# First loads in quarters, K tiles a chunk at a time, Wv ahead of x, and sixteen idle products of the identity

### What does this kernel compute?

```python
q = (Q @ Wq.T + bq).reshape(B, Sq, N_HEADS, HEAD_DIM).transpose(0, 2, 1, 3)
k = (K @ Wk.T + bk).reshape(B, Sk, N_HEADS, HEAD_DIM).transpose(0, 2, 1, 3)
v = (V @ Wv.T + bv).reshape(B, Sk, N_HEADS, HEAD_DIM).transpose(0, 2, 1, 3)
scores = jnp.einsum('bhqd,bhkd->bhqk', q, k) / jnp.sqrt(jnp.asarray(HEAD_DIM, q.dtype))
attn = jax.nn.softmax(scores + mask, axis=-1)
out = jnp.einsum('bhqk,bhkd->bhqd', attn, v)
...
x = x + _L0_xattn_ref(_layernorm(x, axis=-1), ctx_1024, ctx_1024, mask_1x1xSxS2_ff0, ...)
x = x + _L0_attn_ref(_layernorm(x, axis=-1), ...)
x = x + _L0_ffn_ref(_layernorm(x, axis=-1), ...)
```

### What does the change do?

Wk and the first context are loaded and split in three parts (chunk 0, chunk 1, chunks 2 and 3), and Wv is loaded ahead of x. The four K tiles of the first pair have a bank each; chunk 0 of all four is done first, then chunk 1, then chunks 2 and 3 of each tile. ScalarE splits Wv ahead of emptying the K banks, and VectorE makes Wv's low part ahead of the statistics of x. TensorE starts with sixteen products of the identity with itself, whose result nobody reads.

```diff
-        in_halves = (slice(0, CT // 2), slice(CT // 2, CT))
+        in_parts = (slice(0, 1), slice(1, 2), slice(2, CT))
+        PARTS = len(in_parts)
...
+        first_k_bank = (pj[0], pj[1], sc[0], sc[1])
...
-            for i, half in enumerate((slice(0, CT * D // 2), slice(CT * D // 2, CT * D))):
-                eng.dma_start(raw[:, 1, half], io["wk"][:, half]).then_inc(wk_in[i], 16)
-                eng.dma_start(p_flat[:, half], io["ctx"][0][:, half]).then_inc(ctx_in[0] if i else ctx0_in, 16)
-            eng.dma_start(x_nat[:, 0:4, :], io["x"][:, 0:4, :]).then_inc(x_in[0], 16)
+            for i, cs in enumerate(in_parts):
+                part = slice(cs.start * D, cs.stop * D)
+                eng.dma_start(raw[:, 1, part], io["wk"][:, part]).then_inc(wk_in[i], 16)
+                eng.dma_start(p_flat[:, part], io["ctx"][0][:, part]).then_inc(ctx0_in[i], 16)
+            eng.dma_start(m_flat[:, 0:CT * D], io["wv"]).then_inc(wv_in, 16)
             eng.dma_start(bq[:, :], io["bq"]).then_inc(bias_in, 16)
             eng.dma_start(bk[:, :], io["bk"]).then_inc(bias_in, 16)
-            eng.dma_start(m_flat[:, 0:CT * D], io["wv"]).then_inc(wv_in, 16)
+            eng.dma_start(x_nat[:, 0:4, :], io["x"][:, 0:4, :]).then_inc(x_in[0], 16)
...
+            def first_k(g, c):
+                mm = three(eng, first_k_bank[g][:, :], wk_hi[:, c, g * P:(g + 1) * P], wk_lo[:, c, g * P:(g + 1) * P],
+                           c_hi[0][:, c, :], c_lo[0][:, c, :], c == 0, c == CT - 1)
+                if c == CT - 1:
+                    mm.then_inc(kv_done, 1)
...
             def v_tile(n, p, t):
-                if isinstance(n, int) and n == 0 and t == 0:
-                    eng.wait_ge(wv_lo_made, CT)
+                start = isinstance(n, int) and n == 0
                 if t < 2:
-                    eng.wait_ge(k_out, 4 * n + 3 + t)
+                    eng.wait_ge(k_out, t + 1 if start else 4 * n + 3 + t)
                 else:
                     eng.wait_ge(v_out, 4 * n + t - 1)
                 for c in range(CT):
+                    if start and t == 0:
+                        eng.wait_ge(wv_lo_made, c + 1)
...
+            def idle(n):
+
+                eng.wait_ge(ident_made, 1)
+                for _ in range(n):
+                    eng.matmul(po[:, 0:P], ident[:, :], ident[:, :], start=True, stop=True)
+
             def first_pair():
+                idle(16)
+                for c in range(2):
+                    eng.wait_ge(wk_lo_made, c + 1)
+                    eng.wait_ge(ctx0_lo, c + 1)
+                    for g in range(CT):
+                        first_k(g, c)
+                eng.wait_ge(wk_lo_made, PARTS)
+                eng.wait_ge(ctx_lo, 1)
                 for g in range(CT):
-                    k_tile(0, 0, g)
+                    for c in range(2, CT):
+                        first_k(g, c)
                 v_tile(0, 0, 0)
...
+                eng.wait_ge(wv_in, 16)
+                for c in range(CT):
+                    split_hi(wv_hi[:, c, :].rearrange("p (r g d) -> p r g d", r=4, g=CT), wv_by_tile(c)).then_inc(wv_hi_made, 1)
                 eng.wait_ge(bias_in, 2 * 16)
                 k_evac(0, 0)
                 k_evac(0, 1)
-                eng.wait_ge(wv_in, 16)
-                for c in range(CT):
-                    split_hi(wv_hi[:, c, :].rearrange("p (r g d) -> p r g d", r=4, g=CT), wv_by_tile(c)).then_inc(wv_hi_made, 1)
                 k_evac(0, 2)
...
-                layer_norm_stats(0)
-                eng.wait_ge(wv_hi_made, CT)
                 for c in range(CT):
+                    eng.wait_ge(wv_hi_made, c + 1)
                     split_lo(wv_lo[:, c, :].rearrange("p (r g d) -> p r g d", r=4, g=CT), wv_by_tile(c),
                              wv_hi[:, c, :].rearrange("p (r g d) -> p r g d", r=4, g=CT)).then_inc(wv_lo_made, 1)
+                layer_norm_stats(0)
```

More of the change, by code:

```diff
@@ L155, in cross_attention @@
                              "t_lo_made"))
-        ctx0_in, ctx0_hi, ctx0_lo = sem("ctx0_in"), sem("ctx0_hi"), sem("ctx0_lo")
+        first_in, ctx0_hi, ctx0_lo = sem("first_in"), sem("ctx0_hi"), sem("ctx0_lo")
         x_in = [sem(f"x_in{i}") for i in range(2)]
@@ L166, in cross_attention @@
         k_tail, qb_made, wo_in = sem("k_tail"), sem("qb_made"), sem("wo_in")
+        wk_in, ctx0_in = [*wk_in, ctx_in[1]], [first_in, wo_in, ctx_in[0]]
         wk_raw = raw[:, 1, :].rearrange("p (c n) -> p c n", c=CT)
-        in_halves = (slice(0, CT // 2), slice(CT // 2, CT))
+        in_parts = (slice(0, 1), slice(1, 2), slice(2, CT))
+        PARTS = len(in_parts)
         def wv_by_tile(c):
@@ L202, in _ @@
                 eng.dma_start(mask[h * S:(h + 1) * S, :], io["mask"]).then_inc(small_in, 16)
-            eng.wait_ge(wk_lo_made, 2)
+            eng.wait_ge(wk_lo_made, PARTS)
             eng.dma_start(raw[:, 1, :], io["ctx"][1]).then_inc(ctx_in[1], 16)
@@ L296, in tails @@
                 for i, (hi, lo) in enumerate(((wk_hi, wk_lo), (wv_hi, wv_lo))):
+                    eng.wait_ge(k_out, 3 + i)
                     for c in range(CT):
@@ L308, in tail_transposes @@
                 mm.then_inc(tailT_done, 1)
+            def first_k(g, c):
[3 more added lines that the diff above has]
+                    mm.then_inc(kv_done, 1)
             def k_tile(n, p, g):
-                start = isinstance(n, int) and n == 0
-                if g == 0 and not start:
+                if g == 0:
                     eng.wait_ge(ctx_lo, n + 1)
@@ L320, in k_tile @@
                 for c in range(CT):
[L321 to L326, removed]
                     mm = three(eng, pj[g % 2][:, :], wk_hi[:, c, g * P:(g + 1) * P], wk_lo[:, c, g * P:(g + 1) * P],
@@ L473, in ctx_split @@
             def ctx_split(n, p, i):
-                eng.wait_ge(ctx_in[p], 16 * (i + 1))
+                eng.wait_ge(ctx_in[p], 16 * (i + 1 + p))
                 need(eng, kv_done, 8 * (n - 1))
@@ L482, in weight_split @@
                 if i == 0:
-                    eng.wait_ge(wo_in, 4 * 16)
+                    eng.wait_ge(wo_in, (1 + 4) * 16)
                 else:
@@ L492, in k_evac @@
                     need(eng, s_done, 8 * n)
-                eng.activation(K[:, g, :, 0:SM], pj[g % 2][:, :].rearrange("p (j n) -> p j n", j=2),
+                bank = first_k_bank[g] if isinstance(n, int) and n == 0 else pj[g % 2]
+                eng.activation(K[:, g, :, 0:SM], bank[:, :].rearrange("p (j n) -> p j n", j=2),
                                ACT.Identity, bias=bk[:, g:g + 1]).then_inc(k_out, 1)
@@ L517, in first_pair @@
             def first_pair():
-                for i, cs in enumerate(in_halves):
+                for i, cs in enumerate(in_parts):
                     eng.wait_ge(wk_in[i], 16)
                     split_hi(wk_hi[:, cs, :], wk_raw[:, cs, :]).then_inc(wk_hi_made, 1)
-                    eng.wait_ge(ctx_in[0] if i else ctx0_in, 16)
-                    split_hi(c_hi[0][:, cs, :], ctx0_raw[:, cs, :]).then_inc(ctx_hi if i else ctx0_hi, 1)
+                    eng.wait_ge(ctx0_in[i], 16)
+                    split_hi(c_hi[0][:, cs, :], ctx0_raw[:, cs, :]).then_inc(ctx_hi if i == PARTS - 1 else ctx0_hi, 1)
+                eng.wait_ge(wv_in, 16)
+                for c in range(CT):
+                    split_hi(wv_hi[:, c, :].rearrange("p (r g d) -> p r g d", r=4, g=CT), wv_by_tile(c)).then_inc(wv_hi_made, 1)
                 eng.wait_ge(bias_in, 2 * 16)
@@ L689, in first_pair @@
             def first_pair():
-                for i, cs in enumerate(in_halves):
+                for i, cs in enumerate(in_parts):
+                    last = i == PARTS - 1
                     eng.wait_ge(wk_hi_made, i + 1)
                     split_lo(wk_lo[:, cs, :], wk_raw[:, cs, :], wk_hi[:, cs, :]).then_inc(wk_lo_made, 1)
-                    eng.wait_ge(ctx_hi if i else ctx0_hi, 1)
-                    split_lo(c_lo[0][:, cs, :], ctx0_raw[:, cs, :], c_hi[0][:, cs, :]).then_inc(ctx_lo if i else ctx0_lo, 1)
-                layer_norm_stats(0)
-                eng.wait_ge(wv_hi_made, CT)
+                    eng.wait_ge(ctx_hi if last else ctx0_hi, 1 if last else i + 1)
+                    split_lo(c_lo[0][:, cs, :], ctx0_raw[:, cs, :], c_hi[0][:, cs, :]).then_inc(ctx_lo if last else ctx0_lo, 1)
                 for c in range(CT):
+                    eng.wait_ge(wv_hi_made, c + 1)
                     split_lo(wv_lo[:, c, :].rearrange("p (r g d) -> p r g d", r=4, g=CT), wv_by_tile(c),
                              wv_hi[:, c, :].rearrange("p (r g d) -> p r g d", r=4, g=CT)).then_inc(wv_lo_made, 1)
+                layer_norm_stats(0)
                 z_make(0)
```

### What does the profiler show before the change?

The page is one execution under the profiler, slowest core; times in us unless marked ns, Lnnn a source line. Parts: engine busy times, 40 slices in busy tenths (PEclk is TensorE's granted clock), DMA queues, the critical chain, the costliest instruction groups (busy, mean ns, idle before and its releaser), DMA issues. The chain is left out here.

```text
span 739.7 us, 20554 instructions
## 1 busy us (share of the span) xinstructions
PE 703.6 (95%) x8142; PEld 545.6 (74%) x8142; DVE 375.4 (51%) x994; ACT 340.0 (46%) x743; POOL 199.4 (27%) x281
## 2 busy tenths in 40 slices
PE   4999999999999999999999999998999999898994
PEld 3777787787787787787788788776778777674762
DVE  5455334334434424424424425565667777584676
ACT  3525434534534534535435435543344454352674
POOL 0001001001001001001001002027857777734586
PEclk9999999999999999999999999999999999999997
DMA  8311100110110110110110210340000003247960
GB/s 333 90 57 59 58 24 36 59 35 22 57 47 10 57 56 0 57 57 0 57 57 0 57 57 0 113 131 18 2 16 28 29 31 130 98 176 269 368 243 34
DMA packets 15379, 55.96 MB, mean 76 GB/s; under 512 B 3920, under 2 KB 4176, under 8 KB 12388
## 3 DMA queue, kind: packets, MB, share of 16 engines
q1 hardware_dynamic: 11748, 40.64, 15.8%
q0 software_dynamic: 3584, 14.69, 5.4%
HBM read 46.92 MB, written 10.49 MB: 78 GB/s over the span
## 5 line engine op out<-in xcount | busy, mean ns | idle before, releaser
L96 PE MATMUL pj<-W_both 128*128 128x512 f32 x544 | 222.1, 408 | 9.9 <-DVE W_both L595 9.9
L98 PE MATMUL pj<-W_both 128*128 128x512 f32 x544 | 213.5, 393 | 0.0
L97 PE MATMUL pj<-W_both 128*128 128x512 f32 x544 | 212.7, 391 | 0.0
L96 PEld LDWEIGHTS pj<-W_both 128*128 128x128 f32 x544 | 102.6, 189 | 43.1 <-issue 23.5
L236 POOL COPY q_b<-Q_T 128x128 f32 (+1 forms) x32 | 9.3, 290 | 416.0 <-PE tp L359 349.3
L98 PEld LDWEIGHTS pj<-W_both 128*128 128x128 f32 x544 | 102.7, 189 | 23.0
L97 PEld LDWEIGHTS pj<-W_both 128*128 128x128 f32 x544 | 102.9, 189 | 19.1
L493 ACT ACTIVATE K<-pj,bk 128x512 f32<-128x512 f32 x64 | 44.1, 689 | 136.2 <-PE pj L98 136.2
L654 DVE CUSTOM_DVE_ANT_0 m_flat<-sc,mask 128x257 f32<-128x257 f32 x64 | 24.7, 424 | 116.5 <-PE tp L359 95.2
L508 ACT ACTIVATE p_flat<-m_flat,nmax 128x257 f32<-128x257 f32 x128 | 63.8, 501 | 25.5 <-DVE nmax L654 25.5
L500 ACT ACTIVATE V<-pj 128x512 f32<-128x512 f32 x64 | 38.2, 596 | 73.3 <-PE pj L98 71.5
(11 more groups left out here) (364 smaller groups left out, 1142.8 us busy)
## 6 DMA issues: line engine op xcount, KB each, us to landing
raw<-ctx_dram SPq DMA_DIRECT2D x15, 1024.0 KB, 4.8
experts<-w_dram SPq DMA_DIRECT2D x6, 768.0 KB, 5.8
raw<-w_dram SPq DMA_DIRECT2D x4, 1024.0 KB, 4.8
x_nat<-x_dram SPq DMA_DIRECT2D x2, 1024.0 KB, 12.0
rows<-z3s SPq DMA_DIRECT2D x8, 256.0 KB, 2.6
rows<-x_nat SPq DMA_DIRECT2D x8, 256.0 KB, 3.0
rows<-xm SPq DMA_DIRECT2D x8, 256.0 KB, 2.3
raw<-wk_dram SPq DMA_DIRECT2D x2, 512.0 KB, 5.6
```

What stands on the lines that cost most here:

```text
L96: eng.matmul(out, a_hi, b_hi, start=first, stop=False)
L97: eng.matmul(out, a_lo, b_hi, start=False, stop=False)
L98: return eng.matmul(out, a_hi, b_lo, start=False, stop=last)
```

### What were the times without the change?

| what | value |
|---|---|
| time, median of 3 runs | 743.38 us (742.94 to 744.1) |
| the profiled execution: time, span | 741.44 us, 739.7 us |
| TensorE busy | 703.6 us, 95% of the span |
| ScalarE, VectorE busy | 340.0 us, 375.4 us |
| first matmul starts | 9.93 us |
| first V product starts | 23.34 us |
| first z transpose starts | 28.91 us |
| first Q product starts | 41.71 us |

### Did it help?

New time over old: 0.996, so close to no change.

The changed kernel takes 740.55 us (median of 17 runs) against 743.53 us for the kernel before, run beside it: a ratio of 0.996 with a 95% interval of 0.9948 to 0.9973, that is 3.0 us less (2.0 to 3.9). One run of 1134.7 us, at a granted clock of 0.557, is left out of the comparison.

The account below looks back on a forecast made before the run. The start was taken as bound by the wait for first operands, then by TensorE. K ending at 18.9 instead of 23.16 us (4.3) plus V's 0.2 wait for Wv gives 4.5 us less: 738.9 us, between 737.8 and 740.9.

Parts of the forecast that it names:

- What bounded the start: First K products: TensorE idle until 9.9 us, then products 0.42 us apart for 4.8 us; the gain there is 4.5 us.
- If the same bytes arrive in the same order: Chunks 2 and 3 of K: condition for the last low part being ready at 12.33 us, so TensorE doesn't wait.
- The idle products' early term: Ahead of K: sixteen idle products from 1.53 us end near 7.5, or 8.3 if all slow; K starts at short interval.
- what is won here should reach the end nearly whole: Behind the start: TensorE is packed and 95% busy, so nearly all of the 4.5 us should show at the end.
- the gain without a short interval: First K products: if idle products didn't shorten the interval, about eleven cost 0.2 us more each; gain near 2.3 us.
- The way to slower that was named: Chunks 2 and 3: operands ready near 20 us, K ends at 25.4, kernel about 745.5 us; chance of slower 0.03.
- That z would be ready in time: Behind two V tiles, near 24 us: x lands about 2.5 us later, but no wait for its z is expected.

### Why the prediction held, and where it failed

The prediction was 738.9 us, between 737.8 and 740.9; 740.55 was measured, inside the range and near its slower end.

- **What bounded the start was right.** The forecast was that TensorE's wait of 9.9 us for its first operands, and the slow first products behind it, are what can be won, and that K done by chunks from about 8.0 us ends near 18.9. K began at 7.53 and V at 18.91 us, against 23.34 before. The main cause of the 3.0 us is this: with K taken chunk by chunk across its four tiles, TensorE works on the early chunks while the late ones arrive. With K taken tile by tile again, all else as changed, it stood still for 1.78 and 2.73 us, ran at the long interval once more, and the kernel took 745.79 us, 2.4 us more than the kernel before. So in tile order the loads in parts, the four banks and the idle products win nothing; no run took back the loads in parts, or Wv's place ahead of x, by themselves.
- **"If the same bytes arrive in the same order" was wrong by 0.9 us.** The last low part was ready at 13.25 and not 12.33 us, and TensorE waited 0.54 us for it. The quicker start of K (7.53 instead of 8.0) made that good, which was luck.
- **The idle products' early term was right.** The forecast was that they end between 7.5 and 8.3 us and that K then runs at the short interval. K followed them at 7.53. Of their 32 matmuls 23 touch the 4.86 us up to 6.45 and the other nine or so take 1.08 us: the interval halves on them, before K begins. Without them V started at 20.56 us, 1.65 us later. On the direction the Trainium skill, "TensorE: Matmul & The Clock Gate", Part 1, says that "the default state is throttled, and activity releases the throttle"; the trace agrees, with 0.43 us between K products after an idle start and 0.23 after the idle products.
- **The step that failed: "what is won here should reach the end nearly whole".** 4.5 us were won at the first z transpose and 3.0 us at the end. The late stages took 0.6 to 2.5 us of it back, by the interval of the ratio; the range around the forecast was wide enough for that, but nothing in the forecast gave a reason for it. Without the idle products 2.9 us were won early and 3.3 us at the end (740.15 us, 1.0 to 4.3 by the interval). The forecast had put the gain without a short interval at 2.3 us instead of 4.5; the two times don't show that difference. So the change was not measurably better for its idle products, though the intervals leave room for a part of their 1.65 us.
- **What stands in its place.** In the late stages TensorE pauses for no wait that the profile shows, and its clock falls to the lower level behind some of these pauses. In the profiled execution the changed kernel stops for 1.57 us at 594.5 us, inside a group of 128 small matmuls, and runs at the lower level from 597.0 to 600.5 us (granted clock 0.50, products 0.43 us apart). From the start of the group to the next transposes it needs 8.59 us; the kernel before and the one without idle products don't pause there and need 6.40. With K in tile order the same pause was followed by no fall of the clock, and the step took 7.43 us. So in these executions the pause cost 1.0 us there, since without it TensorE waits 1.18 us for VectorE behind the group, and the clock another 1.2.
- **A longer list is enough to bring that pause.** With 64 increments of a semaphore that nobody waits for, as many entries in TensorE's list of instructions as the sixteen idle products are, and no idle product, the pause stood in the same group (1.58 us, step 8.47 us), and 3.1 us were lost late (1.3 to 4.0 by the interval). With 32 increments it came sixteen matmuls and their weight loads later, which are 32 entries; with 96 it was not in that group, and 38 idle products or a loop of sixteen didn't bring it there either. The Trainium skill, "Runtime: NRT & Kernel Launch", Instruction fetch mechanics, says that a list is refilled in blocks of 16 KiB by the sequencer's own queue, and that crossing a block is mostly hidden; the queue's 31 loads of 0.51 MB agree with the size. In the six traces with the pause it ends 1.2 to 1.4 us after such a load has ended.
- **What stays open.** That the load causes the pause is read from their standing together; no run moved a load alone, and not every load stops TensorE: the kernel before has one from 593.1 to 594.3 us, amid large products, and runs on. The kernel without idle products has one at 596.4 us beside the same group; it runs through the group and then waits 1.18 us for VectorE, in which such a pause could lie hidden. This one pause isn't the whole late loss either. The kernel before and the one without idle products pause elsewhere, for 1.86 us at 643.6 and 640.9 us, where the changed kernel doesn't, and all pauses without a visible wait behind 460 us add up to 3.8 us in the changed kernel, 3.8 before and 4.9 without idle products. Idle products ahead of the old order had the pause (1.30 us) and lost nothing late (741.92 us, z 0.6 us early); as a loop, a much shorter list, they lost most (742.56 us, z 4.4 us early), with pauses of 1.95 and 1.61 us at other places.
- **What goes with the loss is the clock.** Between 460 and 730 us the granted clock is at the lower level for 17.1 us in the profiled execution of the change, and for 10.2 us before and without idle products. Over the changed kernel and the nine made from it or from the one before, the four with 10.2 us or less lost 0.6 to 1.7 us from the first z transpose to the end against the profiled execution of the kernel before, and the six with 13.7 or 17.1 us lost 2.4 to 5.5. That is a standing together over eleven traces and no test, and what makes the clock fall behind one pause and not behind another is not shown. One trace doesn't stand for the median, either: executions of the changed kernel took 738.67 to 743.34 us, at mean granted clocks of 0.981 to 0.989.

The way to slower that was named, operands of chunks 2 and 3 as late as 20 us, did not come near: they were ready at 13.25. That z would be ready in time, with x loaded behind Wv, held: V and the transposes followed each other without a wait for it.

### What carries over to other kernels?

Where the first operands arrive in pieces, order the first products by piece and not by output tile, with a bank for each output; that, and not the warming of TensorE, carried the gain here. Judge a warm-up by a run without it: 1.65 us won in the first 20 us stood plainly in the timeline and could not be seen in the kernel's time. And a lead early in a program that is bound by one engine is only worth what the later stages pass on: here 64 more entries on TensorE's list cost 3.1 us late without winning anything early. So compare traces at the same late group, from the same instruction to the same instruction, and not only at the place of the change.

### What did the hardware show that was not expected?

- Sixteen idle products of one column, with their full weight loads, took 6.99 us, and the products of K behind them, from 8.44 us on, were still 0.43 us apart.
- With K tile by tile the short interval that the idle products had brought was gone after pauses of 1.78 and 2.73 us: the products behind them started 0.43 us apart from 13.29 to 18.55 us. With idle products ahead of the old order a single pause of 2.86 us behind them didn't bring it back: K started at 10.34, 10.64 and 10.88 us.
- An increment of a semaphore on TensorE's queue cost 0.15 us: the first K product started at 11.46 us behind 64 of them and at 16.35 behind 96.
- The same pause of 1.57 us, in the same group of 128 small matmuls, was followed by products 0.43 us apart in one kernel and 0.23 in another.
